# A decoder layer on eight cores: the context's maximum in pieces, its scaling on ScalarE, a second bank late, and a shorter router chain

### Which function is being tuned?

```python
x = x + attention(layernorm(x))            # 4 batches x 256 rows x 256; windows of 128; 16 heads, 4 key heads, rope
x = x + xattn(layernorm(x), ctx, bias)     # both operands through fp8 and back, scale from the global maximum
x = x + ffn(layernorm(x))                  # router: softmax, top 4 of 32 experts; silu(x @ gate.T) * (x @ up.T), then down

def _fp8_quant_dequant(x):
    amax = jnp.max(jnp.abs(x))
    scale = FP8_E4M3_MAX / jnp.maximum(amax, EPS)
    q = jnp.clip(x * scale, -FP8_E4M3_MAX, FP8_E4M3_MAX).astype(jnp.float8_e4m3fn)
    return q.astype(jnp.float32) / scale
```

### Which lines change?

VectorE takes the context's maximum batch by batch (one piece in turn 3, two in turn 4, one in turn 5) and then the maximum of the four; the widened copy goes, and the transpose reads the column broadcast. ScalarE multiplies the context by its scale, and VectorE clamps both sides in one operation. From step 12 on, the second values product of a step has a bank of its own. The epsilons of the second and third variances are added by GpSimd ahead of the power. The logits are read in their PSUM bank, and the indices without a copy. The cross product stands between the two columns of the centred product. TensorE issues the gate of the next chunk ahead of the turn of the last one.

```diff
+OWN_BANK_FROM = 12
...
+        own_o_ps = proj_ps[:, 1, :]
...
+        def o_bank(s, blk):
+
+            return own_o_ps if blk and s >= OWN_BANK_FROM else o_ps[:]
...
-                    wait(pe, o_lo_done, 2 * s + blk)
+                    wait(pe, o_lo_done, 2 * s + (blk if s <= OWN_BANK_FROM else blk - 1))
+                    if (s, blk) == (OWN_BANK_FROM, 1):
+                        pe.wait_ge(proj_free, len(unit_no))
...
-                        last = mm3(o_ps[:], (v_hi[:, b % 2, t, ds], v_lo[:, b % 2, t, ds]),
+                        last = mm3(o_bank(s, blk), (v_hi[:, b % 2, t, ds], v_lo[:, b % 2, t, ds]),
...
-                    nc.tensor.transpose(proj_ps[:, u % 2, 0:P], ctx_amax_wide[:], ident[:]).then_inc(proj_full, 1)
+                    nc.tensor.transpose(proj_ps[:, u % 2, 0:P], amax_row[:].to_broadcast([P, P]), ident[:]).then_inc(proj_full, 1)
...
-                for cc in range(CC):
+                def columns(cc):
                     for n in range(CC):
                         last = nc.tensor.matmul(x3_ps[:, cc, :], ctx_c[:, n, cc * P:(cc + 1) * P], xqt[:, n, :],
                                                 start=False, stop=n == CC - 1, skip_group_check=True)
-                last.then_inc(x3_full, 1)
+                    return last
+
+                columns(0)
...
                 pe.wait_ge(xqt16_done, 1)
                 for cc in range(CC):
                     last = nc.tensor.matmul(cross_ps, xqt16[:, cc, :], ctx_q[:, cc, :], start=cc == 0, stop=cc == CC - 1)
                 last.then_inc(cross_full, 1)
+                columns(1).then_inc(x3_full, 1)
...
                 for c in range(CHUNKS + 2):
                     if c < CHUNKS:
-                        if c:
-                            hidden(c, GATE, gate_ps, silu_done, gate_full)
                         hidden(c, UP, up_ps, h_ready, up_full)
+                    if c + 1 < CHUNKS:
+                        hidden(c + 1, GATE, gate_ps, silu_done, gate_full)
                     if 1 <= c <= CHUNKS:
                         turn(c - 1)
...
+                def ctx_multiply():
+
+                    raw = ctx_raw[:, OWN, :]
+                    act.wait_ge(ctx_scale, 1)
+                    nc.scalar.activation(raw, raw, ACT.Identity, scale=q_scale[:, 1:2]).then_inc(ctx_multiplied, 1)
...
+                    if turn == CTX_AFTER - 1:
+                        ctx_multiply()
...
-                    link(dve, dve_chain, dve_links, last)
-                    nc.vector.tensor_scalar(var_two[:, ts], mean_var_two[:, ts, 1], LN_EPS, None,
-                                            ALU.add).then_inc(var_two_ready, 1)
+                    last.then_inc(var_two_ready, 1)
...
-                def ctx_largest():
+                def ctx_largest(b):
                     dve.wait_ge(ctx_loaded, 16)
-                    link(dve, dve_chain, dve_links, nc.vector.tensor_reduce(
-                        amax_row[:], ctx_raw[:], AX.XY, ALU.max, apply_absolute_value=True))
-                    nc.vector.tensor_copy(ctx_amax_wide[:], amax_row[:].to_broadcast([P, P])).then_inc(ctx_amax, 1)
+                    last = nc.vector.tensor_reduce(amax_rows[:, b:b + 1], ctx_raw[:, b, :], AX.X, ALU.max,
+                                                   apply_absolute_value=True)
+                    if b == B - 1:
+                        link(dve, dve_chain, dve_links, last)
+                        nc.vector.tensor_reduce(amax_row[:], amax_rows[:], AX.X, ALU.max).then_inc(ctx_amax, 1)
...
-                def ctx_scaled():
+                def ctx_clamped():
 
                     raw = ctx_raw[:, OWN, :]
+                    dve.wait_ge(ctx_multiplied, 1)
                     link(dve, dve_chain, dve_links, nc.vector.tensor_scalar(
-                        raw, raw, q_scale[:, 1:2], FP8_MAX, ALU.mult, ALU.min))
-                    link(dve, dve_chain, dve_links, nc.vector.tensor_scalar(
-                        raw, raw, -FP8_MAX, None, ALU.max))
+                        raw, raw, FP8_MAX, -FP8_MAX, ALU.min, ALU.max))
...
-                    if turn == 5:
-                        ctx_largest()
+                    if turn in (3, 4):
+                        ctx_largest(turn - 3)
+                    if turn in (4, 5):
+                        ctx_largest(turn - 2)
...
-                chain(nc.vector.bn_aggr(mean_var_own[:, 1, :], stats_own[:, 1, :]))
-                nc.vector.tensor_scalar(mean_var_own[:, 1, 1:2], mean_var_own[:, 1, 1:2], LN_EPS, None,
-                                        ALU.add).then_inc(third_var, 1)
+                nc.vector.bn_aggr(mean_var_own[:, 1, :], stats_own[:, 1, :]).then_inc(third_var, 1)
...
-                chain(nc.vector.tensor_copy(logits_sb[:], logits_ps))
-                chain(nc.vector.max(top8[:], logits_sb[:]))
-                nc.vector.tensor_scalar(below_top[:], logits_sb[:], top8[:, 0:1], None,
+                chain(nc.vector.max(top8[:], logits_ps))
+                nc.vector.tensor_scalar(below_top[:], logits_ps, top8[:, 0:1], None,
                                         ALU.subtract).then_inc(router_top, 1)
-                chain(nc.vector.max_index(top_at[:], top8[:], logits_sb[:]))
-                chain(nc.vector.tensor_copy(top_no[:], top_at[:, 0:TOP_K]))
-                chain(nc.vector.tensor_tensor(hot[:], expert_no[:], top_no[:].unsqueeze(2).to_broadcast([P, TOP_K, E]),
+                chain(nc.vector.max_index(top_at[:], top8[:], logits_ps))
+                chain(nc.vector.tensor_tensor(hot[:], expert_no[:], top_at[:, 0:TOP_K].unsqueeze(2).to_broadcast([P, TOP_K, E]),
                                               ALU.is_equal))
...
                     pool.wait_ge(var_two_ready, b + 1)
+                    chain(nc.gpsimd.tensor_scalar(var_two[:, ts], mean_var_two[:, ts, 1], LN_EPS, None, ALU.add))
                     nc.gpsimd.tensor_tensor(rstd_two[:, ts], var_two[:, ts], minus_half[:, ts],
                                             ALU.pow).then_inc(rstd_two_ready, 1)
...
                     pool.wait_ge(ready, 1)
+                    chain(nc.gpsimd.tensor_scalar(mean_var_own[:, which, 1:2], mean_var_own[:, which, 1:2], LN_EPS, None,
+                                                  ALU.add))
```

More of the change, by code:

```diff
@@ L166, in bass_decoder_layer @@
         expert_no = sb(top, "expert_no", [P, TOP_K, E], F32)
-        ctx_amax_wide = sb(top, "ctx_amax_wide", [P, P], F32)
+        amax_rows = sb(top, "amax_rows", [P, B], F32)
         stats_own = sb(top, "stats_own", [P, 2, 6], F32)
@@ L257, in bass_decoder_layer @@
         x3t_lo = sb(ctx, "x3t_lo", [P, CC, P], F32R)
-        logits_sb = sb(ctx, "logits_sb", [P, E], F32)
         top8 = sb(ctx, "top8", [P, 8], F32)
         top_at = sb(ctx, "top_at", [P, 8], U32)
-        top_no = sb(ctx, "top_no", [P, TOP_K], F32)
         below_top = sb(ctx, "below_top", [P, E], F32)
@@ L342, in bass_decoder_layer @@
         ctx_scale = sem("ctx_scale")
+        ctx_multiplied = sem("ctx_multiplied")
         ctx_magic = sem("ctx_magic")
@@ L938, in o_half @@
                     wait(act, out_proj, s - 1)
-                    nc.scalar.activation(o_hi[:, s % 2, blk, :], o_ps[:], ACT.Copy).then_inc(o_hi_done, 1)
+                    nc.scalar.activation(o_hi[:, s % 2, blk, :], o_bank(s, blk), ACT.Copy).then_inc(o_hi_done, 1)
                 def key(s):
@@ L1189, in o_half @@
                     dve.wait_ge(o_hi_done, 2 * s + blk + 1)
-                    lower(o_lo[:, s % 2, blk, :], o_ps[:], o_hi[:, s % 2, blk, :]).then_inc(o_lo_done, 1)
+                    lower(o_lo[:, s % 2, blk, :], o_bank(s, blk), o_hi[:, s % 2, blk, :]).then_inc(o_lo_done, 1)
                 def inverse_sums(s):
@@ L1282, in own_stats @@
                     link(dve, dve_chain, dve_links, nc.vector.bn_stats(stats_own[:, which, :], source))
-                    link(dve, dve_chain, dve_links, nc.vector.bn_aggr(mean_var_own[:, which, :], stats_own[:, which, :]))
-                    nc.vector.tensor_scalar(mean_var_own[:, which, 1:2], mean_var_own[:, which, 1:2], LN_EPS, None,
-                                            ALU.add).then_inc(done, 1)
+                    nc.vector.bn_aggr(mean_var_own[:, which, :], stats_own[:, which, :]).then_inc(done, 1)
                 def own_norm(dst, source, which):
@@ L1469, in _ @@
                     if turn == CTX_AFTER - 1:
-                        ctx_scaled()
+                        ctx_clamped()
                     if turn == CTX_AFTER:
```

### Where does the old version spend its time?

The page is one execution under the profiler, slowest core; times in us unless marked ns, Lnnn a source line. Parts: engine busy times, 40 slices in busy tenths (PEclk is TensorE's granted clock), DMA queues, the critical chain, the costliest instruction groups (busy, mean ns, idle before and its releaser), DMA issues.

```text
span 281.3 us, 5730 instructions; the slowest of 8 cores (279.5 to 281.3 us)
## 1 busy us (share of the span) xinstructions
PE 260.2 (92%) x1847; PEld 237.7 (84%) x1847; DVE 242.4 (86%) x660; ACT 219.2 (78%) x566; POOL 192.8 (69%) x161
## 2 busy tenths in 40 slices
PE   5587789899999989999989999999999999999996
PEld 2376578798999979999989998999999988778995
DVE  0749979999999899889998898979998789768983
ACT  1377689999998979697789897989888979447631
POOL 0038669956699968759776578668486859719980
DMA  6887312000020000000000003600049100491000
GB/s 115 288 217 223 87 66 75 2 0 3 1 78 0 0 2 1 2 1 0 2 1 2 0 3 97 242 0 2 0 140 325 43 2 0 131 317 58 1 3 19
DMA packets 4637, 17.96 MB, mean 64 GB/s; under 512 B 768, under 2 KB 1664, under 8 KB 3456
## 3 DMA queue, kind: packets, MB, share of 16 engines
q1 hardware_dynamic: 4608, 17.60, 20.3%
HBM read 17.47 MB, written 0.13 MB: 63 GB/s over the span
## 4 chain that ended last, share of the span: by engine, by line
PE 64%; DVE 20%; ACT 8%; issue 5%; DMA 2%; POOL 0%; DVEq 0%; ACTq 0%; POOLq 0%
PE proj_ps L501 17%; PE acc_ps L501 12%; PE o_ps L501 9%; PE score_ps L501 6%; PE pt_ps L567 5%; PE score_ps L554 3%; ACT probs L919 3%; DVE q_rot L1156 2%; DMA x_res<-x_in 2%; PE gate_ps L501 2%; PE up_ps L501 2%; PE acc L797 2%; DVE q_rot L1139 2%; ACT swap L863 2%; DVE pt_lo L1113 2%
## 5 line engine op out<-in xcount | busy, mean ns | idle before, releaser
L919 ACT ACTIVATE probs<-probs,row_max 128x128 f32<-128x128 f32 (+1 forms) x128 | 57.2, 450 | 7.2 <-DVE row_max L1175 6.4
L1625 POOL TENSOR_TENSOR probs<-probs,row_inv 128x512 f32<-128x512 f32 (+1 forms) x32 | 49.1, 1534 | 9.0 <-DVE row_inv L1198 9.0
L1598 POOL TENSOR_TENSOR swap<-swap,sin_sb 128x512 f32<-128x512 f32 x32 | 45.4, 1417 | 8.0 <-ACT swap L864 7.8
L501 PE MATMUL proj_ps<-xnt_hi,proj_hi 128*128 128x256 f32 x160 | 47.7, 298 | 3.1 <-DVE q_rot L1139 1.1
L501 PE MATMUL proj_ps<-xnt_hi,proj_lo 128*128 128x256 f32 x160 | 45.2, 283 | 0.0
L501 PE MATMUL proj_ps<-xnt_lo,proj_hi 128*128 128x256 f32 x160 | 45.2, 283 | 0.0
L1156 DVE TENSOR_TENSOR q_rot<-q_rot,swap 128x512 f32<-128x512 f32 x32 | 38.1, 1190 | 0.1
L501 PEld LDWEIGHTS proj_ps<-xnt_hi,proj_hi 128*128 128x128 f32 x160 | 30.7, 192 | 5.3 <-DVE q_rot L1139 1.9
L501 PE MATMUL acc_ps<-out_hi,o_hi 128*128 128x256 f32 x120 | 33.8, 282 | 0.0
L501 PE MATMUL acc_ps<-out_lo,o_hi 128*128 128x256 f32 x120 | 33.5, 279 | 0.0
L501 PE MATMUL acc_ps<-out_hi,o_lo 128*128 128x256 f32 x120 | 33.5, 279 | 0.0
(11 more groups left out here) (279 smaller groups left out, 825.0 us busy)
## 6 DMA issues: line engine op xcount, KB each, us to landing
raw_middle<-expert_in SPq DMA_DIRECT2D x3, 1152.0 KB, 11.5
raw_end<-expert_in SPq DMA_DIRECT2D x3, 1152.0 KB, 13.0
raw_early<-expert_in SPq DMA_DIRECT2D x2, 1152.0 KB, 9.3
stage<-wq_in SPq DMA_DIRECT2D x4, 512.0 KB, 5.6
stage<-wo_in SPq DMA_DIRECT2D x4, 512.0 KB, 4.3
x_res<-x_in SPq DMA_DIRECT2D x4, 256.0 KB, 7.1
ctx_raw<-ctx_in SPq DMA_DIRECT2D x1, 1024.0 KB, 8.6
stage<-wk_in SPq DMA_DIRECT2D x1, 512.0 KB, 8.4
```

Source lines behind the costliest of these rows:

```text
L501: last = nc.tensor.matmul(dst, a, b_, start=start and n == 0, stop=stop and n == 2, skip_group_check=skip)
L919: last = nc.scalar.activation(p, p, ACT.Exp, bias=row_max[:, s % 2, h, blk:blk + 1], scale=-1.0, accum_out=row_sum[:, s % 2, h, blk:blk + 1])
L1598: nc.gpsimd.tensor_tensor(v, v, sin_sb[:].unsqueeze(1).to_broadcast([P, 2, T]), ALU.mult).then_inc(rope_sin, 1)
L1625: nc.gpsimd.tensor_tensor(p, p, inv, ALU.mult).then_inc(prob_norm, 1)
```

### How fast was the old version?

| what | us |
|---|---|
| time before, median of 3 (282.28 to 283.56) | 283.04 |
| the profiled execution, its time | 283.11 |
| the profiled execution, its span (slowest of 8 cores; all 279.5 to 281.3) | 281.3 |
| TensorE, VectorE, ScalarE, GpSimd busy | 260.2 (92%), 242.4 (86%), 219.2 (78%), 192.8 (69%) |
| VectorE, context's maximum over 2048 columns (L1320), from 99.5 us, and its widened copy (L1322) | 2.27 and 0.80 |
| VectorE, context's scaling (L1341) and lower clamp (L1343), from 142.2 us | 0.47 and 0.86 |
| TensorE, last output projection ends | 240.9 |
| VectorE, shares ready; first product of the experts ready | 253.7; 254.8 |
| TensorE, last matmul ends | 278.7 |

### What did the forecast say?

The prediction took TensorE to bound the attention turns, GpSimd's queue to hold the quantisation, and a serial chain to follow. Gains of 1.0 + 0.6 + 0.2 + 1.3 = 3.1 us gave 279.9 us, range 278.6 to 281.6 us.

### Did it help?

Faster: a run takes 0.93% less time than it did.

The kernel after takes 280.47 us (median of 6, 279.68 to 281.22), beside 283.02 us before (median of 6): a ratio of 0.9907, with a 95% interval from 0.9882 to 0.9932. That is 1.9 to 3.3 us less. The profiled execution took 280.41 us with a span of 278.3 us; its granted clock was 0.987 to 1.0 on all cores. Medians are of fast runs alone: in one run each of two variants the cores of one die had a granted clock of 0.81 to 0.94, and the kernel took 303.23 and 307.41 us.

What follows compares the result with a forecast made beforehand.

Steps and rivals of the forecast that it cites:

- The maximum in four pieces: Attention turns: context maximum in pieces of about 0.57 us over three turns stops holding TensorE up, 1.0 us gained.
- The scaling on ScalarE: Attention, context scaling ahead of TensorE's 0.9 us wait: one ScalarE pass and one VectorE clamp take back 0.6 us.
- The second bank: Last attention turns: last output projection some 2 us sooner, nearly none arriving because quantisation waits for GpSimd; net 0.2 us.
- The epsilon on GpSimd: Row variances ahead of GpSimd's power: the moved addition costs about 0.3 us per call there.
- The cross product ahead of half of the columns: Behind the quantised rows: cross product ends about 0.55 us sooner; the epsilon's 0.15 us also leaves VectorE; 0.7 us.
- The copies of the logits and of the indices go: Between logits and shares: copies of 0.20 and 0.18 us, each with a 0.02 us step, go; shares about 1.1 us sooner.
- The gate moved ahead: Start of the expert products: the third gate fills TensorE's 0.6 us wait for the first product.
- the part behind the quantised rows: From quantised rows to the end, a serial chain: 0.7 + 0.6 us, 1.3 us gained.

### Why was the prediction right in its range, and where it missed?

The forecast was 279.9 us (278.6 to 281.6 us), faster; 280.47 us was measured. The main cause of the gain is the context's work that left VectorE's place in front of TensorE: from the first exponential to the transposes of the own rows the cores became 1.87 us faster in the mean, over half of the 3.39 us gained from the first exponential to the result. With the maximum in one piece with its copy, and the scaling on VectorE again, 1.62 us of it came back, and with it TensorE's waits of 1.2 and 0.9 us. The time of the slowest core shows less of it (280.96 us, 0.5 us more than after), the mean span of all cores 1.33 us more.

- *The maximum in four pieces takes away TensorE's 1.2 us wait, 1.0 us.* Right in size, 1.04 us, but the pieces alone are only part of it. With the maximum in one piece and no copy 0.56 us came back; with the widened copy of 0.80 us as well, 0.28 us more. The last 0.20 us stay open. A piece took 0.67 us, not the 0.57 us estimated as a quarter of the whole.
- *The scaling on ScalarE, 0.6 us.* Right in kind and too small: 0.83 us, of which 0.78 us came back with it on VectorE. The product takes 0.72 us on ScalarE, well ahead of need (at 133.4 us, for a clamp at 141.8 us), and the clamp is a single operation of 0.41 us in place of 0.47 and 0.86 us.
- *The second bank ends the attention some 2 us sooner, and next to nothing of it arrives, 0.2 us, since GpSimd's queue closes the stretch.* The last output projection ended 1.6 us sooner behind the third batch's last residual addition, and GpSimd's queue does close the stretch: TensorE waits 1.3 us for the row maximum where it waited 0.2 us. (Before, it was a near tie: GpSimd's last power ended at 243.52 us, VectorE's own part at 243.56 us.) But the prediction took this queue as fixed, and the bank reaches it too, through ScalarE: without the bank, ScalarE waits 1.19 us in place of 0.40 us for the values product, splits the expert weights later, and the stretch from that addition to the row maximum takes 25.32 us in place of 24.50 us. The bank is worth 0.82 us. The epsilon on GpSimd costs part of it, 0.39 us: put back on VectorE, the stretch takes 24.11 us. It was put at 0.3 us a call; the two calls in this stretch took 0.93 and 0.23 us. The two together would leave 0.43 us; 0.49 us was measured.
- *The cross product ahead of half of the columns brings the logits 0.55 us sooner, and with the epsilon's 0.15 us gone from VectorE 0.7 us.* This step failed. From the quantised rows to the logits' last product the cores took 3.91 us before and 3.75 us after, 0.16 us less. With the cross product put back behind both columns, all else as after, they took 3.70 us, and the whole way from the quantised rows to the result 31.15 us in place of 31.20 us. VectorE ended the low half 0.21 us sooner there than before, and the one operation that left it in between is the epsilon: the little that was gained is the epsilon's, not the cross product's. The prediction followed VectorE's side of the chain, which did get shorter, and left out that ScalarE's high half then waits 0.2 us longer, and that TensorE does eight products of the high half, 1.2 us, before it comes to the low one. The low half was ready 0.63 us before its turn.
- *The copies of the logits and of the indices go, and the shares come 1.1 us sooner.* From the logits to the shares 3.14 us became 2.72 us, the 0.4 us forecast. With the logits only 0.16 us sooner the shares come 0.58 us sooner. The copies were not put back alone; nothing else changed between the logits and the shares but the third variance's epsilon, which GpSimd now adds.
- *The gate moved ahead fills TensorE's 0.6 us wait for the first expert product.* The wait is gone. With the old order of the gates a wait of 0.2 us was left, since the sooner shares had closed the rest, and the way from the quantised rows to the result took 31.59 us, 0.39 us more. From the start of TensorE's product ahead to that of the first expert product it was 0.92 us before, 0.52 us with the old order and 0.17 us after: 0.40 us by the sooner shares, 0.35 us by the gate. With the 0.16 us of the logits that is 0.91 us of the 1.01 us gained from the quantised rows to the result; 1.3 us were forecast.

The terms add up to 3.1 us and the stretches to 3.39 us, yet the kernel's time fell by 2.55 us. That the sum lies within 0.6 us of the time is in part luck: the part behind the quantised rows was put 0.3 us too high, the scaling and the bank together 0.5 us too low. A part of the difference is plain: the time from the launch to the end exceeds the slowest core's span by 1.78 us before and by 2.11 us after, so 0.33 us are lost outside the span, which no term held. The rest is within the interval (1.9 to 3.3 us), since the slowest core is picked by its start, which varied by 2.9 us between cores in the profiled run after.

### What carries over to other kernels?

Work with no hurry is dear when it stands in one block in front of an operation that another engine waits for: cut it, or move it to an engine that reaches it early, even when its total grows. Before counting a matmul moved forward as a gain, follow all of its products on every engine, the consumers that it pushes back and the order of the engine that will read the faster one. When a stage ends early and its successor does not, look for the queue that still closes it, and then for what feeds that queue.

### What did the runs show of the hardware that was not expected?

- A tiny VectorE operation can last as long as the rest of a GpSimd operation. The subtraction over 8 columns took 1.22 us at 239.38 us and ended at 240.60 us, where GpSimd's lowering of expert weights (768 columns, 1.85 us) ended at 240.57 us; its like at 240.71 us, with GpSimd not lowering, took 0.17 us. Without the second bank the same subtraction began at 241.47 us, took 0.46 us and ended within 0.04 us of the lowering's end. With the epsilon on VectorE an addition over 2 columns took 1.35 us and ended within 0.02 us of the lowering's end. The Trainium skill, "SBUF — State Buffer", section "Terms", says that VectorE and GpSimd share a pair of ports as an exclusive lock held for a whole instruction, so that the loser blocks; the trace agrees, with the 1.22 us beside the 0.17 us.
- The time outside the span of the slowest core differed between programs: it was 1.74 to 1.82 us in every run of the kernel before and of the kernel with the second variances' epsilon on VectorE, and 2.05 to 2.18 us in every run of the kernel after and of its other five variants, which have this epsilon on GpSimd. What makes the 0.33 us was not tried and stays open. With them, moving that epsilon to GpSimd cost about 0.7 us in all (0.39 + 0.33): the kernel after without this part of the change took 279.42 us, in place of 280.47 us.
- A maximum over 2048 columns took 2.27 us, and one over 512 columns 0.67 us, which gives, as an estimate for this reduction, a fixed part of about 0.14 us (0.67 less a third of 2.27 - 0.67). The maximum and its index over 32 columns took 0.20 and 0.19 us read from PSUM, and the same read from SBUF before.
